# Border copies of a depthwise convolution: V's planes and the halo buffer laid out by parts of 24 channels

### Which function is being tuned?

```python
V = conv1x1(x, Wv, bv)
QK = conv1x1(x, Wqk, bqk)
out = window_attention(QK, V)                       # 3 heads of 32, shifted windows, bias and mask
Vp = jnp.pad(V, ((0, 0), (0, 0), (2, 2), (2, 2)), mode='reflect')
conv = lax.conv_general_dilated(Vp, Wdw, (1, 1), 'VALID', feature_group_count=C, ...) + bdw
x = x + conv1x1(conv + out, Wp, bp)
t = t + ffn(layer_norm(t))                          # x as tokens
```

### What does the change do?

`v_own` and the halo buffer are now four planes, one for each part of 24 channels, and inside a part the rows of blocks follow each other, so that a copy of several rows is one run per partition. The steps' tiles are placed in `area` by part, and the stores count on eight semaphores instead of two, so that each part's copies wait only for the stores that lie under it; those of part 0 wait for V alone and are issued inside the last step of the band. Groups have six channels in all bands; seven PSUM banks are used instead of six and five groups stay open instead of four. The mixing is done part by part, after the part's last group. The loop over the first two bands is written out. (Left out below: the places of single tiles, and a statistics buffer cut from three to one.)

```diff
-ROW = C * NB + 1
+PART = CHUNK * NB
+REGION = PART * (WROWS + 1)
+CHUNKS = C // CHUNK
+PLANE = PART * (WROWS + 2) + 1
+STORES = 8
...
         def over_bands(eng, body):
-            with eng.Fori(0, PLAIN - 1) as band:
-                body(band, False, False)
-            body(PLAIN - 1, False, True)
-            body(PLAIN, True, None)
+            for band in range(PLAIN + 1):
+                body(band, band == PLAIN, None if band == PLAIN else band == PLAIN - 1)
...
-        CONV_BANKS = 4, 5, 6, 7, 0, 1
-        OPEN = 4
+        CONV_BANKS = 4, 5, 6, 7, 0, 1, 3
+        OPEN = 5
+        GROUP = CHUNK // 4
+        GROUPS = C // GROUP
+        def v_at(chunk, row, c=0, b=0):
+            return PAD + PLANE * chunk + PART * row + NB * c + b
...
-        def copy_borders(eng, w, wrap):
-            for k in range(2):
-                eng.wait_ge(s_st[k], 16 * UN // 2)
-            for c0 in range(0, C, CHUNK):
-                for to, of, parts, down, side in halo_copies(w):
-                    def copy(row, source, rows):
-                        eng.dma_start(view(area, ROW * row + NB * c0, parts, (ROW, rows), (1, NB * CHUNK), at=to),
-                                      view(v_own, PAD + ROW * source + NB * c0 + side, parts, (ROW, rows), (1, NB * CHUNK),
-                                           at=of)).then_inc(s_halo[c0 // CHUNK], 16)
-                    ...
+        def copy_borders(eng, w, chunk, wrap):
+            if chunk == 0:
+                eng.wait_ge(s_ve, units_of(wrap))
+            for stored in ((), (9, 10), (11, 12, 13, 14), (15,))[chunk]:
+                eng.wait_ge(s_st[stored % STORES], 16 * UN // STORES)
+            for to, of, parts, down, side in halo_copies(w):
+                def copy(row, source, rows):
+                    n = PART * rows
+                    eng.dma_start(view(area, REGION * chunk + PART * row, parts, (1, n), at=to),
+                                  view(v_own, v_at(chunk, source) + side, parts, (1, n), at=of)
+                                  ).then_inc(s_halo[chunk], 16)
+                ...
...
         # SyncE (ScalarE likewise: part 0 ahead of the band, the others after the first q and k are stored)
+            copy_borders(sp, 0, 0, False)
             def body(band, wrap, nxt):
-                sp.wait_ge(s_ve, units_of(wrap))
-                copy_borders(sp, 0, wrap)
+                for chunk in range(1, C // CHUNK):
+                    copy_borders(sp, 0, chunk, wrap)
...
+                    if nxt is not None and n == last_step(nxt) - 1:
+                        copy_borders(sp, 0, 0, nxt)
                     if store is not None:
...
         # TensorE
                 def from_own(g):
                     if g == 3:
                         pe.wait_ge(s_o16, UN)
-                    if g >= 6:
-                        pe.wait_ge(s_ce, g - 5)
+                    if g == 6:
+                        pe.wait_ge(s_qk0_e, 1)
+                    if g >= 7:
+                        pe.wait_ge(s_ce, g - 6)
...
                 def from_halo(g):
-                    c0, n = groups[g]
-                    for chunk in range(C // CHUNK):
-                        if c0 <= CHUNK * chunk <= c0 + n:
-                            pe.wait_ge(s_halo[chunk], 16 * border_copies(wrap))
+                    chunk, first = divmod(GROUP * g, CHUNK)
+                    if first == 0:
+                        pe.wait_ge(s_halo[chunk], 16 * border_copies(wrap))
...
         # VectorE: mixes, now inside the loop over the groups
+                    if first + GROUP == CHUNK:
+                        dve.wait_ge(s_ce, g + 1)
+                        mixes = [(view(v_own, v_at(chunk, 1, 0, NB - 1), 128, (PART, rows), (NB, CHUNK)),
+                                  view(v_own, v_at(chunk, 1), 128, (PART, rows), (NB, CHUNK)), 12)]
+                        if wrap:
+                            mixes.append((slot(WROWS - 1, 1, (1, NB - 1)), slot(WROWS, 1, (1, NB - 1)), 14))
+                        for own, more, col in mixes:
+                            v.tensor_scalar(own, own, cols[:, col:col + 1], None, ALU.mult).then_inc(s_mix, 1)
+                            ...
+                            v.scalar_tensor_tensor(own, more, cols[:, col + 1:col + 2], own, ALU.mult, ALU.add).then_inc(s_mix, 1)
```

More of the change, by code:

```diff
@@ L35 @@
 UNITS_CORE = PLAIN * UNITS + UNITS_WRAP
-ROW = C * NB + 1
 PAD = 32
-AREA, KEPT = 9792, 5680
+AREA, KEPT = 10040, 5680
 KEY_RUNS = ((1, 2, 6, 2, 4), (0, 0, 2, 2, 8), (0, 0, 2, 0, 2), (1, 2, 6, 0, 2), (0, 6, 8, 0, 8), (1, 2, 6, 4, 8))
@@ L64, in build @@
         win = sb("win", [C + 1, (WROWS + 1) * NB, 128])
-        v_own = sb("v_own", [128, PAD + (WROWS + 2) * ROW + PAD])
+        v_own = sb("v_own", [128, PAD + CHUNKS * PLANE + PAD])
         area = sb("area", [128, AREA])
@@ L78, in build @@
         table = sb("table", [128, 4, HEADS, 64])
-        stats = sb("stats", [128, 3, 12, 6])
+        stats = sb("stats", [128, 12, 6])
         meanvar = sb("meanvar", [128, 3, 12, 2])
@@ L108, in build, with region, flat_tile @@
         q_s = keep(512)[0:C, :]
[L110 to L113, removed]
+        def region(k, last=None):
+            a = k * REGION
+            b = AREA if last else a + REGION
+            return cutter(area[:, a:b], b - a)
+        def flat_tile(cut):
+            return cut(4 * C).rearrange("p (t c) -> p t c", t=4)
+        cut = region(0)
         p_s = cut(768).rearrange("p (a h j m) -> p a h j m", a=2, h=HEADS, j=2)
@@ L116, in build @@
         o_s = cut(384).rearrange("p (j c) -> p j c", j=4)
+        rowmax, rden = cut(12), cut(12)
+        cut = region(1)
+        xn = [flat_tile(cut) for _ in range(XN_RING - 1)]
+        xn.append(flat_tile(keep))
+        t_slots = {k: flat_tile(cut) for k in (2, 3)}
+        cut = region(2)
+        t_slots |= {k: flat_tile(cut) for k in (4, 5, 6)}
+        y16 = [cut(768, F16).rearrange("p (j n) -> p j n", j=3)]
+        cut = region(3, True)
+        t_slots |= {k: flat_tile(cut) for k in (0, 1)}
+        t_ring = [t_slots[k] for k in range(T_RING)]
+        y16.append(cut(768, F16).rearrange("p (j n) -> p j n", j=3))
         ht = [cut(256, F16)[0:C, :] for _ in range(2)]
-        y16 = [cut(768, F16).rearrange("p (j n) -> p j n", j=3) for _ in range(2)]
         z8 = [cut(384, F8).rearrange("p (j n) -> p j n", j=3) for _ in range(2)]
         o16 = cut(192, F16).rearrange("p (t c) -> p t c", t=4)
-        rowmax, rden = cut(12), cut(12)
-        tc = cut(384).rearrange("p (t c) -> p t c", t=4)
+        tc = flat_tile(cut)
         zt_s = cut(512)[0:C + 1, :]
@@ L126, in build @@
               for h in h16]
-        at = [(XN_RING - 1 + T_RING) * 4 * C]
+        at = [2 * REGION]
         def early(n):
@@ L186, in build @@
             "z16", "z8", "ffn2", "o16", "o16_biased", "out_ready"))
-        s_st = [sem(f"s_stored{k}") for k in range(2)]
-        counted = range(s_zt_row.num, s_st[1].num + 1)
+        s_st = [sem(f"s_stored{k}") for k in range(STORES)]
+        counted = range(s_zt_row.num, s_st[-1].num + 1)
         block = ctx.enter_context(nc.Block())
         def over_bands(eng, body):
-            with eng.Fori(0, PLAIN - 1) as band:
-                body(band, False, False)
-            body(PLAIN - 1, False, True)
-            body(PLAIN, True, None)
+            for band in range(PLAIN + 1):
+                body(band, band == PLAIN, None if band == PLAIN else band == PLAIN - 1)
         def meet(eng, name):
@@ L277, in turn_bank @@
             return 5 + u % 2
-        CONV_BANKS = 4, 5, 6, 7, 0, 1
-        OPEN = 4
-        def channel_groups(n):
-            per = 512 // n
-            return [(c, min(per, C - c)) for c in range(0, C, per)]
+        CONV_BANKS = 4, 5, 6, 7, 0, 1, 3
[4 more added lines that the diff above has]
+            return PAD + PLANE * chunk + PART * row + NB * c + b
         def halo_copies(w):
@@ L301, in border_copies @@
             return 20 if wrap else 14
-        def copy_borders(eng, w, wrap):
-            for k in range(2):
-                eng.wait_ge(s_st[k], 16 * UN // 2)
-            for c0 in range(0, C, CHUNK):
-                for to, of, parts, down, side in halo_copies(w):
-                    def copy(row, source, rows):
-                        eng.dma_start(view(area, ROW * row + NB * c0, parts, (ROW, rows), (1, NB * CHUNK), at=to),
-                                      view(v_own, PAD + ROW * source + NB * c0 + side, parts, (ROW, rows), (1, NB * CHUNK),
-                                           at=of)).then_inc(s_halo[c0 // CHUNK], 16)
-                    copy(0, 1 + down, WROWS if wrap and down == 1 else rows_of(wrap))
-                    if wrap and down == 1:
-                        copy(WROWS, 0, 1)
+        def copy_borders(eng, w, chunk, wrap):
[9 more added lines that the diff above has]
+                                  ).then_inc(s_halo[chunk], 16)
```

(87 more changed lines are left out.)

2 lines of the change are left out of this document (1 added, 1 removed).

### What does the profiler show before the change?

One profiled execution on the slowest core, in us unless ns is written; L12 is line 12 of the kernel. 1 busy time (PEld: TensorE's weight loads), 2 busy tenths in 40 slices (PEclk: granted clock), 3 DMA queues, 4 the chain that ended last, 5 costly groups with the idle time before them and its releaser, 6 DMA issues. The chain is left out here.

```text
span 960.9 us, 34745 instructions; the slowest of 8 cores (945.6 to 960.9 us)
## 1 busy us (share of the span) xinstructions
PE 790.8 (82%) x13931; PEld 614.1 (64%) x13931; DVE 683.1 (71%) x2384; ACT 609.9 (63%) x1265; POOL 571.1 (59%) x506
## 2 busy tenths in 40 slices
PE   6578889999866888999875988999877777799984
PEld 4457666777655766777654866677655665577762
DVE  4461579999970468999981468999985134578886
ACT  3571378888670177989772067898867005688874
POOL 3230157888870047888882045888886002579997
PEclk9779999999997989999988979999979897889996
DMA  6875211222214421122113321122222520001111
GB/s 169 225 234 124 78 50 37 60 68 69 68 35 105 79 72 52 52 60 68 60 50 90 81 75 52 52 68 60 68 68 64 122 52 18 27 27 52 52 51 50
DMA packets 49316, 70.62 MB, mean 73 GB/s; under 512 B 7360, under 2 KB 46984, under 8 KB 49152
## 3 DMA queue, kind: packets, MB, share of 16 engines
q1 hardware_dynamic: 43681, 61.26, 23.1%
q10 hardware_dynamic: 5472, 7.11, 3.0%
HBM read 41.55 MB, written 12.58 MB: 56 GB/s over the span
## 5 line engine op out<-in xcount | busy, mean ns | idle before, releaser
L678 ACT ACTIVATE kept<-ps 64x256 f32<-64x256 f32 (+3 forms) x384 | 187.9, 489 | 204.1 <-issue 119.8
L678 ACT ACTIVATE area<-ps 128x384 f32<-128x384 f32 (+4 forms) x450 | 221.7, 552 | 100.2 <-PE ps L668 51.6
L1030 POOL TENSOR_TENSOR small<-small,power 128x4 f32<-128x4 f32 (+4 forms) x98 | 136.6, 1394 | 75.7 <-DVE small L845 73.5
L1062 POOL TENSOR_TENSOR area<-area 128x768 f32<-128x768 f32 x64 | 94.1, 1470 | 90.1 <-DVE area L967 89.8
L931 DVE COPY v_own<-ps 128x476 f32<-128x476 f32 (+2 forms) x58 | 37.9, 657 | 129.2 <-PE ps L533 129.2
L1015 DVE TENSOR_SCALAR area<-area,cols 128x512 f16<-128x512 f16 x192 | 112.7, 638 | 2.7 <-ACT area L678 2.3
L1086 POOL CAST area<-area 128x1536 fp8e5<-128x1536 f16 x64 | 96.5, 1508 | 27.2 <-DVE area L1015 27.1
L960 DVE TENSOR_TENSOR area<-ps,table 128x384 f32<-128x384 f32 x144 | 66.1, 504 | 57.3 <-PE ps L497 54.6
L412 PE MATMUL ps<-wv_s,win 97*64 97x96 f32 x1428 | 84.8, 267 | 23.6 <-ACT win L678 20.3
L589 PEld LDWEIGHTS ps<-kept,area 128*64 128x64 f32 x1536 | 69.0, 144 | 43.1 <-issue 39.2
L412 PEld LDWEIGHTS ps<-wv_s,win 97*64 97x64 f32 x1428 | 70.7, 150 | 39.3 <-issue 28.1
(11 more groups left out here) (84 smaller groups left out, 1616.4 us busy)
## 6 DMA issues: line engine op xcount, KB each, us to landing
kept<-in_xr SPq DMA_DIRECT2D x93, 192.0 KB, 2.9
area<-in_xw SPq DMA_DIRECT2D x64, 192.0 KB, 2.6
out<-area SPq DMA_DIRECT2D x64, 192.0 KB, 1.9
conv_own<-in_own SPq DMA_DIRECT2D x16, 384.0 KB, 7.4
area<-v_own SPq DMA_DIRECT2D x40, 102.0 KB
area<-v_own ACTq DMA_DIRECT2D x40, 102.0 KB
conv_halo<-in_halo SPq DMA_DIRECT2D x16, 192.0 KB, 8.3
area<-v_own SPq DMA_DIRECT2D x60, 25.5 KB
```

The lines of the kernel that those rows point to most:

```text
L678: return nc.scalar.activation(o, i, ACT.Copy, scale=scale)
L1030: gp.tensor_tensor(small[:, k, 2, lo:hi], small[:, k, 1, lo:hi], power[:, lo:hi], ALU.pow).then_inc(s_rl, 1)
L1062: gp.tensor_tensor(pp, pp, rowmax.unsqueeze(2).broadcast_to([128, 12, 64]), ALU.subtract).then_inc(s_sub, 1)
```

### How fast was the old version?

| | |
|---|---|
| time, median of 3 runs | 960.67 us (960.17 to 963.6) |
| the profiled execution's own time | 962.68 us |
| its span, slowest core (all eight) | 960.9 us (945.6 to 960.9) |
| PE, DVE, ACT, POOL busy | 790.8, 683.1, 609.9, 571.1 us |
| mean granted TensorE clock of the cores | 0.92 to 0.929 |
| DMA queues q1 (SP) and q10 (ACT) | 61.26 MB in 43681 packets, 7.11 MB in 5472 |
| border copies, per band of four rows of blocks | 24 of 102.0 KB and 32 of 25.5 KB |

### What did the forecast say?

TensorE was taken to set the end of the four border stages, except where it waits for border copies. Waits 24, slow groups 5 and mixing tail 5, less 1 for ScalarE, gave 33 us gained: 928 us, range 917 to 943.

### What happened to the run time?

Run time went down by 1.5%.

The kernel takes 944.97 us (median of 4 runs, 944.57 to 951.19) where the kernel before took 960.42 us beside it (959.53 to 963.6): a ratio of 0.9851, 95% interval 0.9822 to 0.988. That is 15.5 us gained, half of the 33 us that were forecast, and the time lies above the upper end of the range.

A forecast was written before the change was run, and what follows sets the result against it.

The forecast's parts named there:

- the pace of the copies: Border stages: part 0's copies, one run per partition, issue in 0.5 us each, so seven are out in 3.5 us.
- TensorE's waits for copies: Border stages, before the halo matmuls end: of 27.4 us idle on border-copy DMAs, 3 stay and 24 us go.
- The cover: Border stages: five own groups of matmuls on TensorE cover about 4 us while part 0's seven copies go out.
- The early start: Bands 1 to 3: part 0's copies go out as soon as V is stored, about 6 us earlier.
- The lower clock: Halo groups slowed behind the waits, one or two per band, some 0.8 us each: about 5 us gained.
- The mixing tail: End of border stages: shrinks to a quarter, about 1 us per plain band, 2 to 3 in the last: about 5 us.
- ScalarE: Border stages: issuing copies on ScalarE's queue ahead of the last tokens costs perhaps 1 us.
- Slower: Whole kernel: the change makes it slower; chance 0.03, against faster 0.93 and same 0.04.

### Why was the prediction wrong?

The direction was right, the size was not: 33 us forecast, 15.5 us measured.

- **The step that failed: the pace of the copies.** The prediction took 0.5 us for each border copy once it is one run per partition, from plain loads that had been issued at that pace, and so had the first part's copies out in 3.5 us and nearly all of TensorE's waits for copies (24 of the 27.4 us of the slowest core; the mean of the cores was 23.9) gone. In the kernel after, the seven copies of each queue for that part took 5.7 to 6.8 us to issue in the rows of core 4, 0.8 to 0.96 us each, and the halo matmuls still start 11.3, 10.6 and 11.7 us after V in bands 1 to 3. TensorE's waits in the four stages fell from 23.9 to 17.9 us a core, by 6.0 us and not 24. This is the main cause of the shortfall, and it was shown: with a part's seven copies per queue cut to four of the same total bytes, the stages became another 10.7 us shorter and the kernel took 939.4 us. With the small copies spread over more partitions at the same number the stages became 3.5 us shorter and it took 944.2 us, about as the kernel after (945.0). Even the full engines do not reach the pace that was forecast: in the kernel with four copies the 16 DMA engines were busy throughout (share 1.03, core 4, first stage) and moved 204 GB/s, at which the 0.84 MB of one part take 4.1 us (an estimate). The cover was slightly larger than assumed: six groups of own matmuls, 4.4 us, stand ahead of the first halo group, and not five in about 4 us.
- **What brought the 15.5 us.** The piece that stands clear of the noise is that the first part's copies no longer wait for the band's stores: with them put back behind the stores the kernel took 955.7 us, 10.7 us more, and the four stages together 7.3 us more, all of it in bands 1 and 2; its ratio to the kernel before is 0.9944 (0.9922 to 0.9966). The long runs look like a second piece: with rows of the halo buffer one element further apart, so that runs are 1.6 KB again, it took 951.6 us and the stages 6.8 us more, 3.5 of it in the last band; but its ratio to the kernel before, 0.988, cannot be told apart from 0.9851. (That kernel's rows also start at other addresses, as they did before the change.) The mixing by part is the third: from the last halo matmul to the start of the steps the four stages spend 10.3 us where they spent 14.4. The third is read from the two traces alone. The three do not add up to the 15.0 us by which the stages became shorter, as each was taken with the others in place.
- **A term that was left out.** In band 1 of the kernel before, TensorE's own matmuls began 5.7 us after V, and in the kernel after they begin 1.4 us after it; the prediction has nothing for this. Over the four stages it is 3.8 of the 15.0 us. The stage was entered by the jump back of a loop that the change writes out, which is the likely cause and was not tested alone. It pays only with the early copies: with the copies late and the loop written out, band 1's stage took 40.9 us, as before (40.0).
- **The early start was credited to one band too many.** The prediction had copies go out 6 us earlier in bands 1 to 3. In bands 1 and 2 the first packet moved from 6.7 and 6.0 us after V to 1.2; in band 3 it stood at 1.4 already, since the steps that prepare that band run on after the last store.
- **The lower clock.** 5 us were forecast from groups that ran slower behind the waits (band 1 of the kernel before, core 7: a granted clock of 0.50 while the first halo group took 1.85 us, and 1.00 while a later one took 1.05). TensorE's halo matmuls got 1.4 us shorter (62.1 to 60.7 us a core) and its own matmuls 0.7 us longer. Waits remained: behind the one for ScalarE in band 1, on core 4, the second half of the own groups took 3.68 us at a granted clock of 0.62 where the first half, at 1.00, took 2.31.
- **The mixing tail** was forecast at 5 us and gave 4.1.
- **ScalarE.** One us was forecast for issuing copies ahead of the band's last tokens, which ScalarE copies out of PSUM. TensorE, whose fourth group of own matmuls needs that copy done, waited 6.1 us a core for it, but that was no loss of its own: with the token copy put ahead of the border copies this wait was gone, the wait for border copies grew by 6.2 us, and the kernel took 945.8 us.
- **Slower** was given a chance of 0.03. Where only the four-partition copies run, the 16 DMA engines are 0.24 busy (core 4, 82.5 to 83.3 us). But in such a stretch of the kernel before they were 0.26 busy (core 7, 81.5 to 82.3 us), so nothing became slower from these copies, and spreading them left the share at 0.28.

### What carries over to other kernels?

When a transfer of many small copies is on the path, count the copies in each queue and take the time of one from the same queue's rows, not from another kind of copy: here a copy with 102 KB held ScalarE's queue for 0.81 us and SyncE's for 0.91, and one with 25.5 KB for 0.89 and 0.78 (means over the eight cores in bands 0 to 2 of the kernel after), where a plain load had taken 0.5 us. Then look at the busy share of the DMA engines while each kind of copy runs: here it was 0.24 for the small ones, and joining them made the stages 10.7 us shorter, until the engines were full (1.03 at 204 GB/s) and the bytes set the pace. Before an early start is credited, look at each stage for what the start waits on today. And where a wait moves from one engine to another, try the order that removes the new one: here it hid a wait that was there anyway.

### What did the runs show that was not expected?

- Four times longer runs made a copy's issue only 3 to 5% cheaper at the median (0.79 and 0.75 us with runs of 1.6 KB, 0.75 and 0.73 with 6.5 KB), yet the stages 6.8 us shorter in sum in the one execution profiled of each: 3.0 us of TensorE's waits and 3.7 us of its convolution matmuls.
- In the kernel with four copies per part, with 102 KB in nearly each, a copy held its queue longer: the median issue on core 4 was 0.93 us on ScalarE's queue and 0.92 on SyncE's, against 0.75 and 0.73 with 25 and 102 KB mixed in the kernel after. So the pace is not one fixed cost: 12 copies less per queue in a plain band saved 0.5 us each, not 0.8. In that kernel the 16 DMA engines were busy all through the copies (share 1.03, 204 GB/s, core 4, first stage), where they were 0.62 busy at 138 GB/s with small copies between the large ones.
- A copy described row by row over rows that lie against each other moved in as many packets as one described as a single run (42847 in both kernels).
